# Order of VectorE's work beside the last expert: scalings against additions of the result tables

**Profiler page.** One profiled execution on the slowest core, in us unless ns is written; L12 is line 12 of the kernel. 1 busy time (PEld: TensorE's weight loads), 2 busy tenths in 40 slices (PEclk: granted clock), 3 DMA queues, 4 the chain that ended last, 5 costly groups with the idle time before them and its releaser, 6 DMA issues. The chain is left out here.

```text
span 365.0 us, 5838 instructions
## 1 busy us (share of the span) xinstructions
PE 280.2 (77%) x1753; PEld 215.0 (59%) x1768; DVE 285.8 (78%) x477; ACT 225.2 (62%) x474; POOL 259.4 (71%) x225
## 2 busy tenths in 40 slices
PE   7797799786887558868455599978698999999600
PEld 6345465663885335557344455434488999999600
DVE  2699889999999799999889979999777233333755
ACT  2857989879868587678774667499441332232315
POOL 3707589987988889997898989698477554555511
PEclk9999999899999985999988689999999999999955
DMA  7071059645233455434112334500226422001973
GB/s 229 21 233 54 7 164 293 201 158 176 85 135 111 133 148 181 138 108 138 59 57 67 131 128 139 173 1 22 63 79 167 133 68 64 23 27 38 285 201 117
DMA packets 36847, 43.42 MB, mean 119 GB/s; under 512 B 3958, under 2 KB 27387, under 8 KB 36816
## 3 DMA queue, kind: packets, MB, share of 16 engines
q1 hardware_dynamic: 33392, 37.85, 34.8%
q0 software_dynamic: 2304, 4.24, 3.5%
q10 hardware_dynamic: 1120, 0.97, 0.8%
HBM read 30.64 MB, written 12.79 MB: 119 GB/s over the span
## 5 line engine op out<-in xcount | busy, mean ns | idle before, releaser
L1544 POOL TENSOR_TENSOR product<-state,c_wide 128x1024 f32<-128x1024 f32 x62 | 146.3, 2363 | 38.3 <-DVE state L1795 25.2
L1153 ACT ACTIVATE psum<-dt,a_neg 128x512 f32<-128x512 f32 x86 | 57.6, 684 | 33.1 <-DVE state L1795 31.9
L739 PE MATMUL psum<-ident,product 128*128 128x128 f32 x384 | 55.1, 291 | 18.5 <-POOL product L1544 18.2
L1795 DVE TENSOR_TENSOR_SCAN state<-psum,drive 128x512 f32<-128x512 f32 x50 | 59.7, 1213 | 3.8 <-ACT psum L1153 3.6
L739 PEld LDWEIGHTS psum<-ident,product 128*128 128x128 f32 x384 | 46.4, 150 | 26.7 <-POOL product L1544 23.0
L1766 DVE TENSOR_TENSOR drive<-dtu,psum 128x1024 f32<-128x1024 f32 x45 | 54.0, 1200 | 4.3 <-PE psum L703 2.9
L1444 ACT ACTIVATE u<-psum 128x512 f32<-128x512 f32 x40 | 23.9, 597 | 53.1 <-PE psum L1011 53.1
L1795 DVE TENSOR_TENSOR_SCAN state<-psum,carry,drive 128x512 f32<-128x512 f32 x40 | 50.4, 1271 | 0.2
L1627 POOL DMA_INDIRECT slot_rows<-sent,scatter_at x32 | 33.5, 1048 | 12.0 <-issue 6.5
L1680 POOL DMA_INDIRECT result_rows<-state,result_at x24 | 23.3, 970 | 24.2 <-DVE state L2083 24.2
L2083 DVE TENSOR_SCALAR state<-psum,tags 128x128 f32<-128x128 f32 x32 | 11.2, 350 | 35.0 <-PE psum L1023 35.0
(11 more groups left out here) (303 smaller groups left out, 605.3 us busy)
## 6 DMA issues: line engine op xcount, KB each, us to landing
c_wide<-c_rows SPq DMA_DIRECT2D x32, 512.0 KB, 4.3
slot_rows<-blank SPq DMA_DIRECT2D x8, 325.0 KB, 4.7
c_wide<-slot_rows SPq DMA_DIRECT2D x8, 325.0 KB, 3.6
result_rows<-zeros SPq DMA_DIRECT2D x8, 256.0 KB, 5.0
late_rows<-zeros SPq DMA_DIRECT2D x8, 256.0 KB, 4.3
c_wide<-result_rows SPq DMA_DIRECT2D x8, 256.0 KB, 4.9
x_tok<-in_x SPq DMA_DIRECT2D x4, 256.0 KB, 6.4
c_wide<-late_rows SPq DMA_DIRECT2D x4, 256.0 KB, 3.7
```

What stands on the lines that cost most here:

```text
L739: last = nc.tensor.matmul(y_part(j, d), product[:, i, d, j * P:(j + 1) * P], ident[:, :], is_transpose=True, start=False, stop=True, skip_ ...
L1153: nc.scalar.activation(psum[:, A_BANK + d, :], dt[:, q % 2, d, :], ACT.Exp, scale=a_neg[:, n:n + 1]).then_inc(decay_ready, 1)
L1544: nc.gpsimd.tensor_tensor(product[:, U % PRODUCTS, :, :], state[:, U % RING, :, :], wide, ALU.mult).then_inc(product_ready, 1)
L1795: nc.vector.tensor_tensor_scan(state[:, U % RING, d, :], decay, rows, before, ALU.mult, ALU.add).then_inc(scanned, 1)
```

**Timings so far.**

- time, median of 3 runs: 369.85 us (369.5 to 371.35)
- the profiled execution's time: 366.76 us
- its span: 365.0 us
- TensorE busy: 280.2 us (77%)
- VectorE busy: 285.8 us (78%)
- ScalarE busy: 225.2 us (62%)
- GpSimd busy: 259.4 us (71%)

**Task.**

```python
cb = jnp.zeros((N, N_EXP, capacity), x.dtype)          # capacity 640 rows per expert
for k in range(TOP_K):
    cb = cb.at[tok, topi[:, k], rank_sel[k]].add(wts[k])
sec_mask = (cb != 0).astype(x.dtype)
exp_batches = jnp.einsum('nec,nd->ecd', sec_mask, xf)
h = jax.nn.gelu(jnp.einsum('ecd,edh->ech', exp_batches, c_fc), approximate=False)
exp_out = jnp.einsum('ech,ehd->ecd', h, c_proj)
out = jnp.einsum('nec,ecd->nd', cb, exp_out)
...
x = _layernorm(x + ffn(x), axis=-1)
```

**Change tried.** The additions of the first shared table move to later places: none stands ahead of the first two scalings of the last expert, groups 0 and 1 stand ahead of the third, group 2 ahead of the fourth, group 3 behind it. All four additions of the second shared table follow behind the last scaling. The instructions are the same ones.

```diff
             def add_beside(s):
-                for g in [(0,), (1, 2), (3,), ()][s]:
+                for g in [(), (), (0, 1), (2,)][s]:
                     add_first(g)
-                for g in [(), (), (0,), (1, 2)][s]:
-                    add_second(g)
...
                     if s == 2 and e + 2 < N_EXP:
                         copy_turned(e + 2)
 
-            add_second(3)
+            add_first(3)
+            for g in range(GROUPS):
+                add_second(g)
             for g in range(GROUPS):
                 tiles = slice(TPC * g, TPC * (g + 1))
                 dve.wait_ge(late_loaded[0][g], 16)
```

**Estimate beforehand.** The prediction took TensorE's last products, then the waits through VectorE's last scaling, a scatter and the load of its rows, to bound the end. Its terms: -1.8 + 0.3 = -1.5 us, 369.85 to 368.3 us, range 367.5 to 369.9.

**Effect.** Run time stayed within half a per cent, down by 0.45%.

The changed kernel took 367.42 us (median of 42 runs) where the kernel before took 369.4 us (42 runs beside them). The ratio is 0.9955 (95% interval 0.9939 to 0.9971): 1.66 us less, between 1.07 and 2.25. It goes by fast runs alone and is not the ratio of the two medians, which lie 1.98 us apart. Of the 369.85 us that the prediction started from, it makes 368.2 us.

A forecast was written before the change was run, and what follows sets the result against it.

The forecast's parts named there:

- VectorE delays the scaling, TensorE bounds it: Last expert's tail: additions between scalings delay the last scaling; moving them brings it from 345.73 to 343.95, 1.8 us earlier.
- The scatter follows the scaling: Chain behind the last scaling: its 1.8 us carry through scatter to landing (3.48 us) and load (2.89) to the final addition.
- Crowded DMA queues give back 0.3 us: DMA engines where the scatter moves to, share 0.89 from 344 to 347 us: 0.3 us of the gain is lost.
- The additions put off cost nothing: VectorE behind the last scaling: additions end near 350.8, the final addition would start at 351.5; 0.7 us of slack used.
- The case against it, both slipping by 3 us: Crowded queues stretch the moved scatter and delay late rows; both slip 3 us more, time 371.8 us; slower had 0.06.
- The sum: Whole kernel: -1.8 us for the earlier scaling + 0.3 us for crowded DMA queues = -1.5 us, 369.85 to 368.3.

**Why the prediction was right.**

The main cause of the outcome is that the last expert's last scatter starts earlier. Measured from the start of TensorE's last group of products, it started after 5.13 and 5.41 us in two traces of the kernel before and after 3.50 us in both traces of the changed one, 1.6 to 1.9 us earlier. The time fell by 0.45% (0.29 to 0.61%), 1.66 us. With only the last scaling moved behind five additions, and all else as changed, the scatter started 3.09 us later, the first final addition 1.7 to 2.0 us later, and the mean of twelve runs was 1.3 us (0.6 to 2.1, by resampling the runs) above that of the changed kernel beside it.

- **VectorE delays the scaling, TensorE bounds it.** The prediction read the last scaling as 1.9 us late against its product and expected 1.8 us back. It now starts 2.13 us behind the start of TensorE's group of 2.09 us, where before it started 4.01 and 4.30 us behind it. This held. But the additions were only part of the delay: in the kernel before, the addition in front of the last scaling waited for the load of the second shared table, and the chain of waits runs through that load into the scaling (the first line is of the chain, the others of the timeline):

```profile
339.70 5.39 DMA c_wide<-result_rows
...
345.12 0.69 DVE L2055 TENSOR_TENSOR x_tok<-x_tok,c_wide 128x512 f32<-128x512 f32 x1 [0.28 <-DMA c_wide<-result_rows]
345.73 0.34 DVE L2083 TENSOR_SCALAR state<-psum,tags 128x128 f32<-128x128 f32 x1
```

With the loads of the second shared table left out of the kernel before, the last scaling started 3.52 us behind TensorE's group in the one trace. So some 0.5 to 0.8 us of the delay were waits for these loads, which the prediction did not name, and some 1.4 us the additions themselves. The change takes both away.

- **The scatter follows the scaling.** The prediction let the scatter move by as much as the scaling. It moved a little less: in the first pair of traces the scaling by 1.88 us and the scatter by 1.63. For the last scatter GpSimd takes over as the pacemaker: it starts 1.28 us behind the scatter ahead of it, and 1.02 us behind the end of its scaling in place of 0.78. That step the prediction left out; it costs 0.25 us. It also means that the scaling ahead of the last had to come early too. With the last one alone early the scatter moved by 0.3 to 0.6 us, and the time by no amount that its interval separates from none (ratio 1.0004, 0.9985 to 1.0024).
- **Crowded DMA queues give back 0.3 us.** From the scatter's start to the first final addition it took 6.47 and 7.61 us before, 7.42 and 7.13 changed: 0.24 us more in the mean, but one execution differs from the next by 1.1 us. So the size fits and is not shown, and that it fits is in part luck. The scatter did not land more slowly for being moved: from its start it took 3.49 and 4.41 us before, 3.71 and 4.08 changed. The difference in the mean lies in the load behind it, and there in one trace. What is shown is that the scatter shares the DMA engines with the 1 MB load of expert 6's table. Without that load the changed kernel's scatter landed in 2.4 us instead of 3.7 and 4.1, and the kernel's ratio was 0.9924 instead of 0.9955 and 0.998. But in the kernel before it met that load as well: SyncE issues it in four parts, and the scatter landed 0.2 and 0.0 us behind the last part in the two traces of before. In the changed kernel it started before the last parts were issued and landed ahead of the last two parts in one trace (350.81, the parts at 351.92 and 352.72) and of the last one in the other (351.28, the part at 352.04). With the second shared table's loads left out of both kernels, the load of expert 6's table began earlier, the scatter came behind all four parts in both, and a scatter 1.26 us earlier gained 0.23 us. That the scatter's place among these parts decides what an earlier start is worth fits these traces; no run moved that load by itself.
- **The additions put off cost nothing.** The prediction gave them 0.7 us of slack. VectorE was done with them and then waited 1.10 and 1.60 us for expert 7's table in the two traces of the changed kernel. This held. (The case against it, both slipping by 3 us, was priced at 371.8 us; by the prediction's own sum it is 368.3 + 3, 371.3. It did not occur.)
- **The sum.** It was -1.5 us, and the traces give -1.53 us at the first final addition (12.31 to 10.78 in the mean of two), the times -1.66 us. The terms that were off, 0.25 us for GpSimd's pace and a scaling that gained 1.88 and 2.17 us in place of 1.8, pull in opposite directions and are smaller than the variation between executions.

The first pair of traces shows a shorter tail by only 0.68 us (11.60 to 10.92), which looks like a give-back of 0.6 to 0.9 us. A second trace of the kernel before, with 13.02 us, takes the ground from that: in it the load of expert 6's table was issued 3.88 us behind the start of TensorE's group and not 2.59, and the last scatter landed with it.

The Trainium skill, page "DMA: Bandwidth & Descriptors", section "SWDGE vs HWDGE vs iDMA", says that each DMA engine has internal queues, that transfers issued from GpSimd and those issued from SyncE feed different ones, and that the engine goes round them in turn. The traces agree so far that both kinds share the engines: the changed kernel's scatter landed 1.3 to 1.7 us later beside that load than without it. They do not show the turns themselves. Where the load was issued in full ahead of the scatter, the scatter landed behind it or with it (350.32 behind 350.11, 352.05 with 352.05 in the kernel before); it came ahead of parts of the load only where these were issued behind it.

**What to carry to other kernels.**

On an engine that runs its instructions in order, work that nobody waits for should stand behind the instruction that a long chain waits for. The gain is bounded by the next pacemaker (here TensorE's last product, then GpSimd at 1.28 us a scatter). Where bulk loads are in flight, look at which of their parts land before the transfer: here a scatter 1.26 us earlier gained 0.23 us when it stayed behind the whole load. Where the chain ends in DMA waits, compare tails from a common event and take two traces of each kernel: here two traces of the same kernel differed by 1.4 us in the tail, nearly as much as the change was worth.

**What the runs showed of the hardware.**

A scatter instruction of GpSimd took 0.97 us in most cases and longer in some that ran beside VectorE's additions of two operands from SBUF: 1.27 us in the changed kernel (344.05), and, where the last scatter ran into four additions back to back, 2.96 us in the kernel before without the second shared table's and expert 6's loads, whose ratio was 1.0013, against 0.9946 without the former loads alone. Its landing followed 1.4 us behind the end of the instruction (347.00 + 2.96, load issued at 351.33), as in the changed kernel without the same loads (346.46 + 1.03, 348.85); beside expert 6's load it took 2.5 to 3.3 us in the traces of the kernel before and the changed one. The Trainium skill, page "SBUF — State Buffer", section "SBUF: two separate sides", says that VectorE and GpSimd share a pair of ports under an exclusive lock, which a VectorE operation with two SBUF inputs can hold against a GpSimd one that reads SBUF. The 2.96 us would fit that if the scatter instruction reads SBUF, which no run tests. Other scatters beside such additions were hardly longer: in the changed kernel one took 0.97 us (345.84) with an addition from 346.01 to 346.69, and without the same loads the last one ran beside back-to-back additions and took 1.03 us. Which phase or which additions make the difference was not tried and stays open.

The last scatter landed 0.0 to 0.3 us behind the last part of expert 6's load that was issued ahead of its start or within 0.2 us of it, in seven of the eight traces that have this load, by the landing of each transfer. In the eighth, the kernel before without the second shared table's loads, the scatter instruction took 1.76 us and the landing came 1.0 us behind. What makes the two land together was not tried.
